# A four-engine LayerNorm, FFN and scan kernel: low-rank product, LayerNorm sums, and first columns of the scan's input rearranged

## The edit

The `ab` steps are moved between the matmuls of the first LayerNorm, with the base matmuls ahead of the router; the transfer of lora_b goes from ScalarE's queue to SyncE's, and those of wdt go behind the first down weights. The sums of the LayerNorms on VectorE become two additions, the first of them into sq. The preparation of negA and nlp goes from VectorE to GpSimd. For blocks after the first, GpSimd computes the first columns of du*B for 16 states at once, adds them to c0, and makes bu without its first column; ScalarE copies that column from c0 (new step "hd"). All four ORDER tables are rewritten; in the tensor table the down projections of the fourth block's layer 0 from the seventh on now stand in the third block's list instead of the last one alone.

```diff
 TENSOR_ORDER = (
     """
-    ab:0+/0 mean0+/0 var0+ ab:1+/1 ab:2+/2 ab:3+/0 ab:4+/1 router+/2 updelta+/0 lora+/1 experts+ base+ mean0++/0
+    ab:0+/0 mean0+/1 ab:1+/0 ab:2+/2 ab:3+/3 var0+ ab:4+/0 base+ router+/0 updelta+/1 lora+/0 experts+ gu:0+/2
...
-    tp:62-/0 tp:63-/1 g:1/2 yt:2-/0 yt:3-/1 tp:0/3 tp:1/2 down:9+ dx:2/0 dx:3/1 tp:2/3 tp:3/3 ffn1- tp:4/0
+    tp:62-/1 tp:63-/2 g:0/3 yt:2-/1 yt:3-/2 down:6+ tp:0/1 tp:1/2 tp:2/3 down:7+ tp:3/0 tp:4/1 tp:5/2 g:1/3
+    dx:2/0 tp:6/1 tp:7/2 down:8+ dx:3/1 tp:8/2 tp:9/3 down:9+ tp:10/2 tp:11/3 ffn1- mean1+/0 tp:12/2 tp:13/3
...
 VECTOR_ORDER = (
     """
-    xsum0+ mean0+ sqsum0+ var0+ ab:1+ ab:2+ ab:3+ ab:4+ router+ power+ experts+ xsum0++ gu:0+ gu:1+ gu:2+ gu:3+
+    xsum0+ mean0+ sqsum0+ ab:1+ ab:2+ var0+ ab:3+ ab:4+ router+ power+ experts+ xsum0++ gu:0+ gu:1+ gu:2+ gu:3+
...
@@ SyncE
             sp.dma_start(resw[:, :], res[:, C_ROUTER:]).then_inc(s_res, 16)
+            sp.dma_start(lb1_sb, lb1).then_inc(s_lb1, 16)
...
                     sp.dma_start(down_sb[:, i % 2, :], down_w[i]).then_inc(s_downw[i % 2], 16)
+                    if i == 0 and c == 0:
+                        for lo, hi in ((0, ONE), (ONE + 1, P)):
+                            sp.dma_start(wdt[lo:hi, :, :], ...
...
                 elif s == "ab" and i == 0:
-                    for lo, hi in ((0, ONE), (ONE + 1, P)):
-                        sp.dma_start(wdt[lo:hi, :, :], ...
...
@@ VectorE
-            def add_up(src, sm, tb, sem_):
-                V.tensor_reduce(sm[:, 0:tb], src[:, :, 0:tb].rearrange("p k t -> p t k"), AX_X,
-                                ALU.add).then_inc(sem_, 2)
+            def add_up(src, sm, tb, sem_, n):
+                V.tensor_tensor(sq[:, 0:2, 0:tb], src[:, 0:2, 0:tb], src[:, 2:4, 0:tb], ALU.add).then_inc(sem_, 1)
+                dve.wait_ge(sem_, n + 1)
+                V.tensor_tensor(sm[:, 0:tb], sq[:, 0, 0:tb], sq[:, 1, 0:tb], ALU.add).then_inc(sem_, 1)
+
+            def squares_free(l, c):
+                at = LN_ORDER.index((l, c))
+                if at:
+                    dve.wait_ge(s_var[LN_ORDER[at - 1][0]], LN_ORDER[at - 1][1] + 1)
...
@@ ScalarE
+                elif s == "hd":
+                    jg, n, K = unit(i, c)
+                    act.wait_ge(s_c0, 2 * c - 2 + jg + 1)
+                    after(act, s_scan, pieces_to(K - NBU))
+                    b = bu[:, K % NBU, 0:JG * tb].rearrange("p (j t) -> p j t", j=JG)
+                    A(b[:, :, 0:1], c0[:, jg * JG:(jg + 1) * JG, n:n + 1], ACT.Copy).then_inc(s_hd, 1)
...
@@ GpSimd, step "c0"
-                    TT(c0[:, jj, :], c0[:, jj, :], hprev[:, jj, :], ALU.mult).then_inc(s_c0, 1)
+                    TT(c0[:, jj, :], c0[:, jj, :], hprev[:, jj, :], ALU.mult).then_inc(s_cc, 1)
+                    pool.wait_ge(s_du, NP * c + 2 * i + 2)
+                    for k in range(4):
+                        pool.wait_ge(s_bb[k], 16 * c + 16)
+                    TT(bu0[:, :, :], du[:, jj, 0:1].to_broadcast([P, JG, NS]),
+                       Bb[:, :, 0:1].rearrange("p n o -> p o n").to_broadcast([P, JG, NS]), ALU.mult).then_inc(s_cc, 1)
+                    pool.wait_ge(s_cc, 2 * (2 * c - 2 + i) + 2)
+                    TT(c0[:, jj, :], c0[:, jj, :], bu0[:, :, :], ALU.add).then_inc(s_c0, 1)
@@ GpSimd, step "bu"
+                    lo = 1 if c else 0
-                    b = bu[:, K % NBU, 0:JG * tb].rearrange("p (j t) -> p j t", j=JG)
-                    TT(b, du[:, jg * JG:(jg + 1) * JG, 0:tb], Bb[:, n:n + 1, 0:tb].to_broadcast([P, JG, tb]),
+                    b = bu[:, K % NBU, 0:JG * tb].rearrange("p (j t) -> p j t", j=JG)[:, :, lo:tb]
+                    TT(b, du[:, jg * JG:(jg + 1) * JG, lo:tb], Bb[:, n:n + 1, lo:tb].to_broadcast([P, JG, tb - lo]),
                        ALU.mult).then_inc(s_bu, 1)
-                    if c:
-                        pool.wait_ge(s_c0, 2 * c - 2 + jg + 1)
-                        pool.wait_ge(s_bu, K + 1)
-                        TT(b[:, :, 0:1], b[:, :, 0:1], c0[:, jg * JG:(jg + 1) * JG, n:n + 1],
-                           ALU.add).then_inc(s_hd, 1)
```

More of the change, by code:

```diff
@@ L81 @@
[L81 to L90, removed]
@@ L91 @@
-    """,
-    """
[L93 to L102, removed]
@@ new lines @@
+    loraout+ mean0++/0 tay:0+ down:0+ tay:1+ gu:1+/1 gu:2+/2 down:1+ gu:3+/1 down:2+ gu:4+/1 down:3+ gu:5+/1
+    down:4+ gu:6+/1 down:5+ gu:7+/1 down:6+ gu:8+/1 gu:9+/2 down:7+ down:8+ tay:2+ var0++ tay:3+ down:9+
+    router++/0 updelta++/1 mean1+/0 lora++/2 experts++ gu:0++/3 gu:1++/1 var1+ gu:2++/2
+    """,
+    """
+    mean0++/0 winx:0/1 winx:1/2 winx:2/1 winx:3/2 gu:3+/3 gu:4+/1 base+ tay:0+ wx/2 tay:1+ rms tay:2+ ct/2
+    tay:3+ dx:0/2 down:0+ down:1+ dx:1/3 loraout+ gu:5+/1 g:0/2 down:2+ down:3+ gu:6+/1 down:4+ gu:7+/1 gu:8+/2
@@ new lines @@
+    gu:9+/1 tp:0/3 tp:1/3 down:5+ down:6+ var0++ tp:2/2 tp:3/3 down:7+ g:1/1 router++/0 updelta++/1 lora++/0
+    experts++ down:8+ down:9+ dx:2/0 dx:3/1 tp:4/2 base++ mean1+/0 tp:5/2 tp:6/3 tay:0++ gu:0++/1 var1+ tp:7/2
+    tp:8/3 tp:9/1 tay:1++ winx:0+/0 winx:1+/1 winx:2+/0 tp:10/2 tp:11/1 tp:12/3 down:0++ winx:3+/1 tp:13/2
+    tp:14/3 tay:2++ tp:15/2 tp:16/3 tay:3++ tp:17/2 tp:18/3 loraout++ tp:19/0 tp:20/2 tp:21/3 tp:22/0 tp:23/2
+    gu:1++/3 tp:24/0 tp:25/2 gu:2++/3 tp:26/0 tp:27/2 g:2/0 tp:28/1 tp:29/2 gu:3++/3 tp:30/0 tp:31/1 gu:4++/2
@@ new lines @@
+    gu:5++/0 down:1++ yt:0/1 yt:1/3 down:2++ tp:32/1 tp:33/3 tp:34/2 tp:35/0 tp:36/1 wx+/3 tp:37/0 g:3/1 tp:38/0
+    tp:39/2 rms+ tp:40/0 tp:41/2 gu:6++/1 ct+/0 tp:42/2 down:3++ dx:0+/0 tp:43/2 tp:44/3 down:4++ dx:1+/1
+    tp:45/2 tp:46/3 down:5++ tp:47/2 tp:48/3 down:6++ tp:49/2 tp:50/3 gu:7++/0 tp:51/2 tp:52/3 tp:53/2 gu:8++/0
+    tp:54/2 tp:55/1 gu:9++/3 tp:56/0 tp:57/1
+    """,
+    """
+    mean0++/2 g:0/0 tp:58-/1 tp:59-/3 var0++ tp:60-/1 tp:61-/3 down:7+ g:1/0 dx:2/1 tp:62-/2 tp:63-/3 dx:3/0
@@ new lines @@
+    down:8+ yt:2-/2 yt:3-/3 down:9+ tp:0/2 tp:1/3 ffn1- mean1+/1 tp:2/2 tp:3/3 wout:0- tp:4/2 tp:5/3 wout:1-
+    tp:6/2 tp:7/3 tp:8/0 var1+ wout:2- tp:9/0 winx:0+/1 winx:1+/0 tp:10/1 router++/2 tp:11/1 tp:12/3 tp:13/2
+    tp:14/0 wout:3- tp:15/1 updelta++/3 winx:2+/0 tp:16/1 tp:17/2 base++ tp:18/0 tp:19/1 tp:20/2 tp:21/3 g:2/0
+    lora++/1 tp:22/0 tp:23/2 experts++ winx:3+/3 tp:24/0 tp:25/2 tay:0++ tp:26/0 tp:27/2 g:3/3 loraout++ tp:28/0
+    tp:29/1 gu:0++/2 tp:30/0 tp:31/1 gu:1++/3 yt:0/0 yt:1/1 tp:32/2 tay:1++ tp:33/0 tp:34/1 tp:35/2 wx+/3
@@ new lines @@
+    tp:36/0 tp:37/1 gu:2++/2 rms+ tp:38/0 tp:39/1 down:0++ tp:40/0 tp:41/1 ct+/2 dx:0+/3 dx:1+/2 tay:2++ tp:42/0
+    tp:43/1 tay:3++ tp:44/0 tp:45/1 gu:3++/3 tp:46/0 tp:47/1 down:1++ down:2++ tp:48/0 tp:49/1 gu:4++/3 tp:50/0
+    tp:51/1 gu:5++/2 gu:6++/0 tp:52/1 tp:53/2 tp:54/3 down:3++ tp:55/1 gu:7++/2 tp:56/0 tp:57/1 gu:8++/3 tp:58/0
+    tp:59/1 down:4++ tp:60/0 tp:61/1 down:5++ gu:9++/0
+    """,
+    """
+    tp:62-/1 tp:63-/2 g:0/3 yt:2-/1 yt:3-/2 down:6+ tp:0/1 tp:1/2 tp:2/3 down:7+ tp:3/0 tp:4/1 tp:5/2 g:1/3
@@ new lines @@
+    dx:2/0 tp:6/1 tp:7/2 down:8+ dx:3/1 tp:8/2 tp:9/3 down:9+ tp:10/2 tp:11/3 ffn1- mean1+/0 tp:12/2 tp:13/3
+    wout:0- var1+ tp:14/1 tp:15/2 tp:16/3 wout:1- winx:0+/0 winx:1+/1 winx:2+/0 tp:17/2 tp:18/3 winx:3+/1
+    tp:19/2 tp:20/3 wout:2- tp:21/2 tp:22/3 wout:3- tp:23/2 tp:24/3 tp:25/2 tp:26/3 tp:27/2 tp:28/3 tp:29/2
+    tp:30/3 tp:31/2 yt:0/3 g:2/0 yt:1/2 tp:32/3 tp:33/2 tp:34/1 tp:35/0 g:3/3 tp:36/1 tp:37/3 g:0+/2 tp:38/0
+    tp:39/1 tp:40/3 tp:41/2 wx+/0 g:1+/1 rms+ tp:42/2 tp:43/3 tp:44/2 tp:45/3 tp:46/1 ct+/0 dx:0+/2 dx:1+/0
@@ new lines @@
+    tp:47/1 tp:48/3 tp:49/1 dx:2+/1 tp:50/2 tp:51/3 tp:52/2 tp:53/3 tp:54/2 dx:3+/0 tp:55/2 tp:56/3 tp:57/2
+    tp:58/2 tp:59/3 tp:60/2 tp:61/3 tp:62/2 tp:63/3 yt:2/2 yt:3/3 g:2+/1
+    """,
+    """
+    tp:0/2 tp:1/3 ffn1- yo:1/0 tp:2/1 tp:3/2 tp:4/3 wout:0- tp:5/1 ya:3 tp:6/2 ya:5 tp:7/1 tp:8/3 wout:1- tp:9/1
+    tp:10/2 tp:11/3 ya:7 tp:12/1 ya:9 tp:13/2 wout:2- tp:14/1 tp:15/2 tp:16/3 ya:11 ya:13 tp:17/1 wout:3-
+    tp:18/1 tp:19/2 tp:20/3 ya:15 tp:21/1 ya:17 tp:22/2 tp:23/3 ffn1 tp:24/1 tp:25/2 ya:19 tp:26/1 ya:21 tp:27/3
@@ L122 @@
+    tp:28/1 ya:23 tp:29/2 tp:30/1 ya:25 tp:31/3 ya:27 yt:0/1 tp:32/2 ya:29 tp:33/3 ya:31 tp:34/1 tp:35/2 tp:36/3
+    tp:37/0 yo:3/1 ya:35 tp:38/2 tp:39/0 wout:0 wout:1 tp:40/0 tp:41/2 tp:42/3 ya:37 tp:43/0 ya:39 tp:44/2
+    tp:45/3 ya:41 tp:46/0 tp:47/2 ya:43 tp:48/3 ya:45 tp:49/0 ya:47 g:3/2 tp:50/0 tp:51/3 ya:49 tp:52/0 tp:53/2
+    ya:51 tp:54/3 tp:55/0 ya:53 tp:56/0 tp:57/2 tp:58/3 tp:59/0 ya:55 ya:57 ya:59 tp:60/0 tp:61/2 tp:62/3
+    tp:63/2 ya:61 yt:2/0 ya:63 wout:2 wout:3
     """,
@@ L169 @@
-    st:52 sc:56 st:54 sc:57 sc:58 st:56 sc:59 sc:60 st:58 sc:61 sc:62 st:60 sc:63 st:62 fin:2 fin:3 out
+    xsum0+ mean0+ sqsum0+ ab:1+ ab:2+ var0+ ab:3+ ab:4+ router+ power+ experts+ xsum0++ gu:0+ gu:1+ gu:2+ gu:3+
+    gu:4+ gu:5+ gu:6+ gu:7+ gu:8+ mean0++ gu:9+ sqsum0++ var0++ x1+ xsum1+ router++ mean1+ power++ sqsum1+
+    experts++ gu:0++ gu:1++
+    """,
+    """
```

(101 more changed lines are left out.)

164 lines of the change are left out of this document (36 added, 128 removed).

## What the kernel has to compute

```python
def reference(...):                       # x: 1 x 1024 tokens x 512, float32
    xn = layernorm(x)
    # layer 0: Taylor-like attention, sparsemax-routed low-rank experts, gated FFN
    up, d = xn @ up_w.T, xn @ gate_w.T - local_point
    attn0 = up @ lao.T + sum(exp(m*log|d| - disc[m]) * sign(d)**m * up * keep(m) @ fuse[m].T for m in 1..6)
    ffn0 = silu(xn @ ffn_gate_w.T) * (xn @ ffn_up_w.T) @ ffn_down_w.T
    w = sparsemax(xn @ W_router.T + b_router)
    x = x + attn0 + ffn0 + xn @ W_base.T + b_base + experts(xn, lora_A, w, lora_B)
    xn = layernorm(x)
    # layer 1: Mamba block (1024 channels, 16 states) and a linear layer with a low-rank part
    xc, gate = split(xn @ W_in.T);  u = silu(causal_conv4(xc) + conv_b)
    ts, B, C = rms(split(u @ W_x.T, 32, 16, 16))
    dt = softplus(ts @ W_dt.T + b_dt);  A = -exp(A_log)
    for t in range(1024):
        h = h * exp(dt[t][:, None] * A) + (dt[t] * u[t])[:, None] * B[t][None, :]
        y[t] = h @ C[t]
    attn1 = ((y + u * D) * silu(gate)) @ W_out.T
    return x + attn1 + xn @ w.T + b + 2.0 * xn @ (lora_a @ lora_b)
```

## The kernel as it stood

| | us |
|---|---|
| median of 3 runs | 807.5 |
| the profiled execution, its own time | 804.98 |
| its span in the profile | 803.2 |
| TensorE matmul busy | 744.3 (93%) |
| VectorE busy | 589.6 (73%) |
| GpSimd busy | 532.9 (66%) |
| ScalarE busy | 516.0 (64%) |

### One profiled run, no edit

The page is one execution under the profiler, slowest core; times in us unless marked ns, Lnnn a source line. Parts: engine busy times, 40 slices in busy tenths (PEclk is TensorE's granted clock), DMA queues, the critical chain, the costliest instruction groups (busy, mean ns, idle before and its releaser), DMA issues. The chain is left out here.

```text
span 803.2 us, 12946 instructions
## 1 busy us (share of the span) xinstructions
PE 744.3 (93%) x3956; PEld 647.8 (81%) x3956; DVE 589.6 (73%) x775; ACT 516.0 (64%) x1224; POOL 532.9 (66%) x424
## 2 busy tenths in 40 slices
...
GB/s 197 160 143 160 120 156 132 158 134 248 158 92 145 126 71 145 177 74 119 67 159 147 141 119 28 236 171 16 118 26 74 139 124 34 27 80 28 1 2 27
DMA packets 35901, 89.92 MB, mean 112 GB/s; under 512 B 4529, under 2 KB 9961, under 8 KB 35833
## 3 DMA queue, kind: packets, MB, share of 16 engines
...
## 5 line engine op out<-in xcount | busy, mean ns | idle before, releaser
L1323 POOL TENSOR_TENSOR bu<-du,Bb 128x1024 f32<-128x1024 f32 x128 | 302.1, 2365 | 33.4 <-DVE hs L1006 31.4
L1006 DVE TENSOR_TENSOR_SCAN hs<-dA,bu 128x512 f32<-128x512 f32 x256 | 300.6, 1208 | 21.3 <-ACT dA L1217 16.2
L1217 ACT ACTIVATE dA<-dt,negA 128x255 f32<-128x255 f32 x512 | 218.6, 463 | 71.8 <-DVE hs L1006 69.1
L607 PE MATMUL fr<-xn,ring 128*128 128x256 f32 x992 | 223.9, 382 | 0.4
L607 PEld LDWEIGHTS fr<-xn,ring 128*128 128x128 f32 x992 | 187.9, 192 | 26.8 <-DVE h L943 1.3
L1022 DVE SCALAR_TENSOR_TENSOR yacc<-fr,ct,yacc 128x512 f32<-128x512 f32 x210 | 147.8, 739 | 33.9 <-PE fr L610 32.9
L610 PE MATMUL fr<-cst,hs 128*128 128x128 f32 x1024 | 143.4, 284 | 25.5 <-DVE hs L1006 14.2
L610 PEld LDWEIGHTS fr<-cst,hs 128*128 128x128 f32 x1024 | 123.1, 147 | 43.2 <-issue 18.5
L1259 POOL TENSOR_TENSOR h<-h,sig 128x256 f32<-128x256 f32 x40 | 28.9, 730 | 143.7 <-ACT sig L1061 143.6
L607 PE MATMUL acc<-h,down_sb 128*128 128x256 f32 x320 | 75.2, 380 | 1.3 <-DMA down_sb<-down_w 0.9
L607 PEld LDWEIGHTS acc<-h,down_sb 128*128 128x128 f32 x320 | 59.2, 190 | 8.9 <-issue 1.1
...
## 6 DMA issues: line engine op xcount, KB each, us to landing
...
```

The costliest lines, as they stand in the source:

```text
L607: return nc.tensor.matmul(out, w, x, start=start, stop=stop, skip_group_check=True)
L1006: V.tensor_tensor_scan(hs[:, K % NHS, cols], dA[p % 2][:, :], bu[:, K % NBU, cols], 0.0, ALU.mult, ALU.add).then_inc(s_scan, 1)
L1217: m = A(dA[p % 2][:, d * tb + 1:(d + 1) * tb], dt[:, j, 1:tb], ACT.Exp, scale=negA[:, j, n:n + 1])
L1323: TT(b, du[:, jg * JG:(jg + 1) * JG, 0:tb], Bb[:, n:n + 1, 0:tb].to_broadcast([P, JG, tb]), ALU.mult).then_inc(s_bu, 1)
```

## Measured

New time over old: 0.9848, so faster.

The changed kernel took 793.77 us (median of 4 runs, 792.02 to 794.33), the kernel before 806.46 us beside it (802.56 to 807.68). The ratio is 0.9848, with a 95% interval from 0.9819 to 0.9878: 12.7 us less. The profiled execution has a span of 792.5 us, 10.7 us less than before.

The account below looks back on a forecast made before the run. The prediction saw two limiting stretches: TensorE unfed at the start, and TensorE idling from 600 to 700 us while GpSimd is busy. It summed 3.5 + 9 + 5 = 17.5 us, giving 790 us, between 773 and 806.

Parts of the forecast that it names:

- The start, put at 3.5 us: At the kernel's start, low-rank multiplications between LayerNorm matmuls and moved wdt transfers let the first large matmul start earlier: 3.5 us.
- TensorE, 30.00 of 30 us busy, passes it on: From 30 to 60 us TensorE, busy throughout, was to pass on the 3.5 us won at the start.
- The head addition off GpSimd, put at 9 us: From 600 to 700 us GpSimd saves 0.36 us a unit over some 28 units: 10 us, counted as 9.
- The clock and later down projections, put at 5 us: From 600 to 700 us the clock costs about 13 us; later down projections and quicker feed return about 5.
- The other savings, put at nothing: The remaining savings fall where TensorE is full and were counted as nothing.
- The way to slower, 819 us: 96 ScalarE copies delay exponentials and scans by 0.2 to 0.3 us a unit, some 24 us; chance of slower 0.16.

## Looking back

### Why the prediction was right in its total and wrong in its parts

The forecast was 790 us between 773 and 806, and 793.77 us were measured, 12.7 us less than before. The main cause of the gain is the opening: the low-rank products inside the first LayerNorm, w1 landing early, and a first TensorE list that fills the places which the moved matmuls leave. With these alone in the kernel before (and negA and nlp prepared on GpSimd) it took 797.1 us, 8.3 of the 12.7 us. Copying the first columns on ScalarE adds 4.0 us, measured by putting the addition back on GpSimd in the changed kernel (797.8 us), or 4.8 by the ratios to the kernel before measured beside each. Three points in the traces are used below: the first x1 (the additions on VectorE that end the first block's layer 0), the third block's last multiplications by its gates on GpSimd, and the end; between them lie the middle stage and the last one. Each trace is of a single execution.

- **The start, put at 3.5 us: about right for itself, too low for the opening.** The mechanism was as told: the first large matmul came at 18.28 us against 23.70 us for the router, and w1 no longer made VectorE wait (first addition at 11.55 us instead of 20.95). That is 5.4 us; with the start of before put back into the changed kernel, 3.5 us were lost at the end by medians (4.2 by the ratios to the kernel before measured beside each) and 4.8 at the first x1. But the lead at the first x1 was 7.75 us. The other 3.0 us were in no term of the sum; half of them are waits of TensorE, 1.5 us for down weights and normalized input, which the changed first list does not have.
- **"TensorE, 30.00 of 30 us busy, passes it on": the step that was too easy.** With the start alone put into the kernel before, nothing was passed on: 806.9 against 805.29 us, since TensorE then idled 4.83 us behind the experts' matmuls and was granted half of full speed, 1.2 GHz, from 37.5 to 44.3 us. An engine that is full in the trace before is full in that order only. Taking the base matmuls (7.07 us) from the place where they covered VectorE's work opened the gap; the gate-and-up step and the experts' output matmuls, 5.5 us, closed it.
- **The head addition off GpSimd, put at 9 us: over-sized.** The prediction took 0.36 us from each of some 28 units between 600 and 700 us, a unit being the product bu of 2.36 us on GpSimd; the trace has 24 additions there, and most of what they free is not time of the kernel. Put back in the changed kernel the additions cost 4.0 us. A share of 94 of 100 us did not make GpSimd the limit: from 560 us the scans of the kernel before waited 1.5 us for it. With the addition gone, GpSimd's waits for scans rose from 31.4 to 60.6 us over the run (40.3 us in the changed lists with the addition). The loose stretch of TensorE that was to shrink, from about 590 us to the multiplications by the gates, went from 89.04 to 87.85 us; in the changed lists it is 90.02 us with the addition. The middle stage as a whole took 571.24 instead of 571.88 us: the copies take 3.5 us from it, and the new lists without them add 2.3 to 2.9 us to it (574.21 and 574.75 us).
- **The clock and later down projections, put at 5 us: nothing there.** The granted clock in the loose stretch is 0.81 before and after. The last stage is 2.3 us shorter, 121.46 to 119.15 us, which every run with the changed lists shows (118.98 to 119.17) and those with the old ones do not (121.46 to 122.76). But that is no gain of the lists behind the first x1: with the start, the addition and the sums of before, the changed lists took 693.38 us from there to the end, against 693.34. What fits is the last block's fourth delta projection with the steps behind it, which ran at 702.20 us, in the last stage, and now runs at 650.88 us, in the middle one; that it alone does it was not tried.
- **The other savings, put at nothing: near enough.** VectorE's sums went from 23.2 to 16.7 us busy. With the old start in the changed lists, the router came at 22.22 us with reductions and at 21.51 us with additions, and TensorE had waited in both for the additions into w (0.7 and 0.5 us). The first x1 came at 106.12 us with reductions and at 106.90 us with additions, so no gain shows there; the clock records begin later in the second of these two traces, at 30.8 instead of 28.5 us. The Trainium skill, in "VectorE: DVE Perf Modes", section "Rules for kernel authors", calls the reduction the slowest operation of this engine and advises restructuring. The trace agrees so far as two additions took 1.11 us (0.69 + 0.42) where the reduction took 1.88 us at the start.
- **The way to slower, 819 us, by 96 copies on ScalarE that delay the scans: did not come.** The copies cost 195 ns each as forecast, 18.0 us in all, with 1.6 us of idle time ahead of them, and the scans' waits for dA fell from 16.2 to 9.2 us.

The total came near 793.8 us because the opening won 4 us more than was put for the start, and the rest 9 us less than the 14 put for it; that the two errors partly cancel is luck. Measured each against the kernel before beside it, the parts account for the whole: undoing the start costs 0.52% and undoing the copies 0.59%, and the lists without them and without the new sums win 0.43%, together 1.54% where the whole change wins 1.52%. Each of these figures is uncertain by 0.2 to 0.4%. What stays open is which of the later lists' moves gains and which loses, since only their sum was measured.
